# Two raw image buffers with packing spread over the steps, normalisation on VectorE, and routed rows that carry their shares

## The diff under test

Raw images get two buffers on different partitions, so an image is loaded two iterations ahead. The eight packing operations of an iteration (`pack`) are placed two in step 0, none in step 4 and one in every other step. The three normalisations (`normalise`) leave ScalarE, which took a scale and a shift that GpSimd had prepared, for VectorE (`normalised`, which subtracts the mean and multiplies), and the gain and offset of the first one are merged into its two passes. A scattered row is 192 wide: 128 features and the token's 64 shares; the scatter waits for both. The operations that picked six gains per token out of the shares (`match`, `gains`) are gone; in the slot stage, y is multiplied by the share of the tile's expert as it leaves PSUM, and the last phase only adds six gathered rows.

```diff
+PACKS = ((0, 1), (2,), (3,), (4,), (), (5,), (6,), (7,))
...
-XROOM = 6
+XROOM = 8
...
-        image = pixels[0:48].rearrange("p (t x) -> p t x", x=GRID * PS)
+        image = [pixels[64 * q:64 * q + 48].rearrange("p (t x) -> p t x", x=GRID * PS) for q in range(2)]
...
-        x_slots = nc.dram_tensor("x_slots", [EXPERTS * STRIDE, 128], F32, kind="Internal").ap()
+        x_slots = nc.dram_tensor("x_slots", [EXPERTS * STRIDE, ROW], F32, kind="Internal").ap()
...
-            load_image(0)
+            load_image(0, 0)
+            load_image(1, 1)
...
-            sp.wait_ge(pack_done, At(sp, 0).nth(0, 7, 8))
-            load_image(1)
...
                     if n >= XROOM:
-                        sp.wait_ge(xg_t, n - XROOM + 1)
+                        sp.wait_ge(ye_read, n - XROOM + 1)
...
-            def normalise(n, dst, src):
-                for j in range(4):
-                    last = go(dst[:, j, :], src[:, j, :], ACT.Identity, bias=shift[:, n, j:j + 1],
-                              scale=rstd[:, n, j:j + 1])
-                return last
...
-                    if s == 0 and on(1):
-                        act.wait_ge(shift_ready[0], v[1])
-                        act.wait_ge(h0_shifted, v[2])
-                        normalise(0, z, bank[0:T, 1, :].rearrange("p (j d) -> p j d", j=4)).then_inc(z_ready, 1)
...
-                        if on(-1):
-                            act.wait_ge(image_in, at.images(-1))
-                            act.wait_ge(conv_done, v[1])
-                            pack(at, 0, 0).then_inc(pack_done, 1)
...
-                    if s == 5 and on(-1):
-                        pack(at, 1, 0).then_inc(pack_done, 1)
-                        pack(at, 1, 1).then_inc(pack_done, 1)
...
-                        if on(-1):
-                            pack(at, 3, 0).then_inc(pack_done, 1)
-                            pack(at, 3, 1).then_inc(pack_done, 1)
+                    if on(-1):
+                        if s == 0:
+                            act.wait_ge(image_in[at.par(-1)], at.images(-1))
+                            act.wait_ge(conv_done, v[1])
+                        for n in PACKS[s]:
+                            pack(at, n // 2, n % 2).then_inc(pack_done, 1)
...
+            def normalised(n, dst, src):
+                for j in range(4):
+                    last = V.tensor_scalar(dst[:, j, :], src[:, j, :], mv[:, n, j, 0:1], rstd[:, n, j:j + 1],
+                                           ALU.subtract, ALU.mult)
+                return last
...
+                        if on(1):
+                            dve.wait_ge(rstd_ready[0], v[1])
+                            dve.wait_ge(h0b_ready, v[2])
+                            for j in range(4):
+                                last = V.scalar_tensor_tensor(h0[:, j, :], bank[0:T, 1, 128 * j:128 * j + 128], mv[:, 0, j, 0:1],
+                                                              lng_sb[:], ALU.subtract, ALU.mult)
+                            last.then_inc(z_ready, 1)
...
-            V.tensor_tensor(z[:], z[:], lng_sb[:].unsqueeze(1).to_broadcast([T, 4, 128]), ALU.mult
-                                            ).then_inc(z_scaled, 1)
+                            for j in range(4):
+                                last = V.scalar_tensor_tensor(h0[:, j, :], h0[:, j, :], rstd[:, 0, j:j + 1], lnb_sb[:],
+                                                              ALU.mult, ALU.add)
+                            last.then_inc(h0_shifted, 1)
...
+                    if s == 3 and on(1):
+                        dve.wait_ge(rstd_ready[1], v[1])
+                        dve.wait_ge(xn1_t, v[2])
+                        normalised(1, xn1, h0).then_inc(xn1_ready, 1)
...
-                    if s in (3, 4, 5, 6) and at.sparse(5):
-                        j = s - 3
...
-                        for c in range(TOPK):
-                            last = V.scalar_tensor_tensor(match[:, c, :], key_e[:, j, :], six[:, j, c:c + 1],
-                                                          share_tok[:, j, 0:EXPERTS], ALU.is_equal, ALU.mult,
-                                                          accum_out=gains[:, j, c:c + 1])
...
-                    V.tensor_copy(y_e[:, t % 3, :], bank[:, 6 + t % 2, 0:TILE]).then_inc(ye_read, 1)
+                    expert = dve.value_load(expert_of[0:1, t:t + 1], min_val=0, max_val=EXPERTS - 1)
+                    for h in range(2):
+                        last = V.tensor_scalar(y_e[:, t % 3, 128 * h:128 * h + 128], bank[:, 6 + t % 2, 128 * h:128 * h + 128],
+                                               xg[:, t % XROOM, bass.ds(expert + (ROW * h + 128), 1)], None, ALU.mult)
+                    last.then_inc(ye_read, 1)
...
-                            for j in range(4):
-                                w = WIDTH[j]
-                                to = 4 * EXPERTS + 8 * j + n
-                                last = V.scalar_tensor_tensor(sum_sb[q][0:w, j, :], yg[0:w, q, TOPK * j + n, :],
-                                                              keys[0:w, (c - 1) % 4, to:to + 1], sum_sb[q][0:w, j, :],
-                                                              ALU.mult, ALU.add)
+                            V.tensor_tensor(sum_sb[q].rearrange("p j d -> p (j d)"), sum_sb[q].rearrange("p j d -> p (j d)"),
+                                            yg[:, q, 4 * n:4 * n + 4, :].rearrange("p j d -> p (j d)"), ALU.add
+                                            ).then_inc(combined, 1)
...
-                G.tensor_scalar(neg_mean[:, n, :], mv[:, n, :, 0], -1.0, None, ALU.mult)
...
-                G.tensor_tensor(shift[:, n, :], neg_mean[:, n, :], rstd[:, n, :], ALU.mult).then_inc(shift_ready[n], 1)
...
                 if lo == 0:
-                    hold(pool, index_ready, at.v[k])
+                    pool.wait_ge(index_ready, at.v[k])
+                    hold(pool, share_tok_ready, at.v[k])
...
-                                         xn2[at.ring(k)][0:w, j, :], None,
+                                         rows[at.ring(k)][0:w, j, :], None,
```

More of the change, by code:

```diff
@@ L46 @@
 TILE = 256
+ROW = 128 + 64
 TILES = (SPARSE * PAIR * TOPK + EXPERTS * (TILE - 1)) // TILE
@@ L144, in vit_layer @@
         h1 = [sb(f"h1{q}", [T, 4, 128]) for q in range(2)]
-        xn2 = [sb(f"xn2{q}", [T, 4, 128]) for q in range(RING)]
+        rows = [sb(f"rows{q}", [T, 4, ROW]) for q in range(RING)]
+        xn2 = [t[:, :, 0:128] for t in rows]
+        share_tok = [t[:, :, 128:ROW] for t in rows]
         xT2 = [sb(f"xT2{q}", [128, COLS]) for q in range(2)]
-        before_f = xn2[0][:].rearrange("p j d -> p (j d)")[:, 0:2 * T].rearrange("p (a b) -> p a b", a=2)
+        before_f = rows[0][:].rearrange("p j d -> p (j d)")[:, 0:2 * T].rearrange("p (a b) -> p a b", a=2)
         logit = sb("logit", [T, 4, EXPERTS])
@@ L158, in vit_layer @@
         slot = sb("slot", [T, 4, EXPERTS])
-        share_tok = sb("share_tok", [T, 4, 128])
         counts = sb("counts", [T, EXPERTS])
-        key = sb("key", [T, 4 * EXPERTS + 4 * 8])
-        key_e = key[:, 0:4 * EXPERTS].rearrange("p (j e) -> p j e", j=4)
-        gains = key[:, 4 * EXPERTS:].rearrange("p (j k) -> p j k", j=4)
+        key = sb("key", [T, 4 * EXPERTS])
+        key_e = key[:].rearrange("p (j e) -> p j e", j=4)
         first_slot = sb("first_slot", [T, EXPERTS])
@@ L180, in part @@
             return room[:, slot_room[-2]:slot_room[-1]].rearrange("p (s n) -> p s n", s=n)
-        xg = part(TILE, XROOM)
+        xg = part(2 * ROW, XROOM)
         xgT = part(TILE, 2)
@@ L205, in late @@
             return dead[0][0:rows, dead[1] - width:dead[1]]
-        keys = late(T, 4 * (4 * EXPERTS + 32)).rearrange("p (c n) -> p c n", c=4)
+        keys = late(T, 4 * 4 * EXPERTS).rearrange("p (c n) -> p c n", c=4)
         silu_b = q_sb[0][:, 0, 0:PAIR]
@@ L237, in vit_layer @@
         pair_of = outT[:].rearrange("p a n -> p (a n)")[0:1, 0:TILES].bitcast(I32)
+        expert_of = late(1, TILES).bitcast(I32)
         wanted = heads[:, 0:TILES]
@@ L243, in vit_layer @@
         y_sb = xT1
-        out_sb = [z, h0]
+        out_sb = [heads_tok[:].rearrange("p j h d -> p j (h d)"), h0[:]]
         consts_in = sem("consts_in")
@@ L248, in vit_layer @@
         presets = sem("presets")
-        image_in = sem("image_in")
+        image_in = sems("image_in", 2)
         h1_kept = sems("h1_kept", 2)
@@ L275, in vit_layer @@
         rstd_ready = [per_pair(f"rstd_ready{n}") for n in range(3)]
-        shift_ready = [per_pair(f"shift_ready{n}") for n in range(3)]
         z_ready = per_pair("z_ready")
-        z_scaled = per_pair("z_scaled")
         h0_shifted = per_pair("h0_shifted")
@@ L314, in vit_layer @@
         summed = several_per_pair("summed", 5)
-        keyed = several_per_pair("keyed", 3)
+        keyed = several_per_pair("keyed", 2)
         index_ready = per_pair("index_ready")
-        matched = several_per_pair("matched", 4)
+        key_ready = per_pair("key_ready")
```

(85 more changed lines are left out.)

34 lines of the change are left out of this document (3 added, 31 removed).

## What the kernel has to compute

```python
tok = concat([main, xl, xr, yu, yd])            # stride-16 patches of the image and of its four shifts
h = layernorm(tok) * ln_g + ln_b                 # class token in front: 197 tokens of 128 features
h = h + attention(layernorm(h))                  # 8 heads of 16
...
n = layernorm(h)
topk_p, topk_i = top_k(softmax(n @ router_w.T + bias), 6)
topk_p = topk_p / (sum(topk_p) + 1e-9)
shared = sum(silu(n @ gate_s) * (n @ up_s) @ down_s) / 2
sparse = sum over the 6 chosen e, in capacity: topk_p[e] * (silu(n @ gate_e) * (n @ up_e) @ down_e)
out = h + shared + sparse
```

## The kernel as it stood

| | us |
|---|---|
| median of 3 runs | 2841.47 |
| lowest, highest | 2834.44, 2841.59 |
| the profiled execution, its own time | 2844.68 |
| its span in the trace | 2842.9 |
| busy in the span: PE, PEld (weight load) | 2443.7, 1609.6 |
| busy in the span: DVE (VectorE), ACT (ScalarE), POOL (GpSimd) | 1731.3, 1395.9, 1304.7 |

### Profiler output for the unedited kernel

The page is one execution under the profiler, slowest core; times in us unless marked ns, Lnnn a source line. Parts: engine busy times, 40 slices in busy tenths (PEclk is TensorE's granted clock), DMA queues, the critical chain, the costliest instruction groups (busy, mean ns, idle before and its releaser), DMA issues. The chain is left out here.

```text
span 2842.9 us, 52999 instructions
## 1 busy us (share of the span) xinstructions
PE 2443.7 (86%) x14435; PEld 1609.6 (57%) x14435; DVE 1731.3 (61%) x5659; ACT 1395.9 (49%) x2443; POOL 1304.7 (46%) x1606
## 2 busy tenths in 40 slices
PE   2788888888888888888950999999999999999999
PEld 1454555555555555555640888888555555555555
DVE  3356776766767676565750444444577777777764
ACT  4676676766767677676620444444222222222222
POOL 0015666666666664110110222222477777777710
PEclk8688777777777777887865999999999999999999
DMA  7224434344343442322003444444555565556542
GB/s 158 32 28 73 73 65 75 62 74 75 62 76 62 73 75 48 49 37 38 19 30 115 142 153 152 152 153 153 165 156 156 151 162 151 161 156 156 147 122 77
DMA packets 265844, 288.82 MB, mean 102 GB/s; under 512 B 49809, under 2 KB 246662, under 8 KB 265176
## 3 DMA queue, kind: packets, MB, share of 16 engines
q1 hardware_dynamic: 227160, 237.34, 35.6%
q0 software_dynamic: 38400, 48.19, 6.9%
HBM read 195.63 MB, written 90.01 MB: 100 GB/s over the span
## 5 line engine op out<-in xcount | busy, mean ns | idle before, releaser
L1540 POOL DMA_INDIRECT room<-y_slots,index x480 | 552.4, 1151 | 175.2 <-issue 172.2
L1476 POOL DMA_INDIRECT x_slots<-xn,index x480 | 483.1, 1006 | 175.1 <-issue 175.1
L1083 ACT ACTIVATE room<-bank 128x394 f32<-128x394 f32 x396 | 197.6, 499 | 598.1 <-PE bank L888 578.6
L643 PE MATMUL bank<-q_sb,k_sb 32*99 32x197 f32 x2048 | 296.4, 416 | 184.6 <-ACT probT L962 184.6
L937 ACT ACTIVATE room<-room 48x784 f32<-48x784 f32 x256 | 390.4, 1525 | 19.3 <-DMA room<-in_x 16.0
L1152 DVE TENSOR_REDUCE negm<-bank 99x4 f32<-99x788 f32 x256 | 249.6, 975 | 207.8 <-PE bank L631 207.7
L1390 DVE TENSOR_TENSOR room<-room,bank 128x394 f32<-128x394 f32 x396 | 222.6, 562 | 241.8 <-PE bank L890 236.5
L888 PE MATMUL bank<-x_now,gu_sb 128*128 128x394 f32 x792 | 328.0, 496 | 3.9 <-DMA x_now<-x_keep 3.9
L962 ACT ACTIVATE probT<-bank 99x788 f32<-99x788 f32 x256 | 211.8, 827 | 238.2 <-PE bank L643 235.9
L890 PE MATMUL bank<-x_now,gu_sb 128*128 128x394 f32 x792 | 327.4, 495 | 0.0
L868 PE MATMUL bank<-room,down_sb 128*128 128x394 f32 x792 | 326.5, 494 | 0.0
(11 more groups left out here) (188 smaller groups left out, 4019.8 us busy)
## 6 DMA issues: line engine op xcount, KB each, us to landing
room<-shares SPq DMA_DIRECT2D x768, 98.5 KB
room<-in_x SPq DMA_DIRECT2D x192, 196.0 KB
room<-x_slots SPq DMA_DIRECT2D x248, 128.0 KB, 2.1
y_slots<-room SPq DMA_DIRECT2D x248, 128.0 KB, 2.0
x_slots<-room SPq DMA_DIRECT2D x64, 128.0 KB, 1.7
x_slots<-xn,index POOLq DMA_INDIRECT x480, 2.4
room<-y_slots,index POOLq DMA_INDIRECT x480
h_keep<-h SPq DMA_DIRECT2D x32, 198.0 KB
```

The source lines that it names most:

```text
L643: last = mm(bank[0:T, 5 + n, NTOK * kt:NTOK * kt + NTOK], k[32 * r:32 * r + 32, g, j:j + T], q[32 * r:32 * r + 32, g, NTOK * b:NTOK * b + ...
L1476: G.indirect_dma_start(x_slots, bass.IndirectOffsetOnAxis(ap=index[at.ring(k)][0:w, j, c:c + 1], axis=0), xn2[at.ring(k)][0:w, j, :], None ...
L1540: G.indirect_dma_start(yg[0:w, c % 2, n, :], None, y_slots, bass.IndirectOffsetOnAxis(ap=index_y[c][0:w, j, n % TOPK:n % TOPK + 1], axis=0 ...
```

## Forecast, written ahead of the run

The prediction took TensorE's waits for ScalarE's late exponentials, and the half clock after them, to bound the first phase. Its sum was 2841 - 234 + 20 = 2627, rounded to 2630 us, with a range of 2510 to 2770 us.

## Timing with the edit

| | before | after |
|---|---|---|
| median, us | 2841.53 (4 runs) | 2625.91 (4 runs) |
| lowest, highest | 2834.44, 2844.55 | 2613.31, 2629.08 |
| the profiled execution, its span | 2844.68, 2842.9 | 2626.58, 2624.5 |
| busy in the span: PE, DVE, ACT, POOL | 2443.7, 1731.3, 1395.9, 1304.7 | 2286.7, 1749.4, 1261.9, 1248.9 |

A forecast was written before the change was run, and what follows sets the result against it.

The forecast's parts named there:

- the gain of the first phase: First phase: 6.5 us saved in each of 36 iterations, 234 us in all.
- the allowance for the other stages: Slot stage, wider zero tails and two images loaded ahead of the constants at the start: 20 us set against the gain.
- What bounds the first phase: First phase: TensorE has least slack and stops only for ScalarE's exponentials, late behind packing and normalisation; 6.5 us per iteration.
- The clock behind the waits: First phase: after long waits TensorE runs at 1.2 GHz for 11.2 us of an iteration, costing about 5.6 us more.
- How much of the 12 us per iteration comes back: First phase: up to 12 of 44 us per iteration hang on late exponentials; 6.5 us of them were expected back.
- The new wait: First phase, step 0: ScalarE's two packings there may make a new short wait; no size given.
- its rival: First phase: VectorE, held behind GpSimd, delays maxima 3 us beyond the saving per iteration; near 2950 us; slower by over 0.3%: 0.09.
- The slot stage: Slot stage: stays bound by TensorE despite two scalings for one copy on VectorE and wider tiles; within the 20 us allowed.
- VectorE's sum in the first phase: First phase: VectorE loses 24 matches and gains sixteen short operations, roughly even.
- The dense phase: Dense phase: TensorE runs at full clock, so relieving VectorE there gives nothing.

## Review

### Why the prediction's total was right, and which of its steps were not

The time predicted was 2630 us and the time measured 2625.91 us. The total agrees more closely than its terms do: the gain of the first phase was forecast 43 us too small, and the allowance for the other stages about 38 us too small. That the two misses nearly cancel is luck.

**What bounds the first phase: right.** The prediction said that TensorE, the engine with least slack, stops there only where ScalarE's exponentials come late, because packing and normalisation stand in front of them. With both parts put back in the changed kernel, the first phase took 1468.9 us against 1209.9 us, and PE waited 98.8 us for exponentials between 400 and 1100 us, as before (102.6 us) and unlike the changed kernel (16.9 us). This is the main cause of the measured outcome: 259.0 of the 276.8 us that the first phase lost. The old places of the packing alone cost 70.6 us, the normalisation on ScalarE alone 125.5 us. Two points were missing. The prediction had the spreading take a packing from steps 5 and 7, while it takes one from steps 4 and 6 too. And moving the normalisation also takes two small operations per normalisation off GpSimd: with the normalisation alone put back, an iteration with scatters took 39.7 us instead of 35.9, and GpSimd's work and gaps filled 501.1 of 500 us, so there its queue and not ScalarE's set the pace.

**The clock behind the waits: right in kind, too small in size.** In the kernel before, two long waits of an iteration, 2.2 and 3.3 us, were followed by stretches at a granted clock of 0.50, that is at 1.2 GHz. The prediction counted 11.2 us of them; they lasted 10.0 and 5.2 us, 15.2 us in all, and so cost about 7.6 us and not 5.6. In the iteration read after the change one is left, 9.8 us (711.2 to 721 us) behind the one wait of 2.9 us. Between 400 and 1100 us the mean granted clock rose from 0.77 to 0.93. The Trainium skill, "TensorE: Matmul & The Clock Gate", Part 1 (The HAM clock gate), says that the gate has only these two levels; the stretches read at 0.50 and 1.00 agree. The same section of the Trainium skill puts the penalty of the ramp under 1% of a typical kernel's span. Here the half-clock stretches of one iteration of the kernel before, 15.2 us at half speed, cost about 7.6 of 44.4 us, and the measurement decides.

**How much of the 12 us per iteration comes back: mis-sized.** The prediction let up to 12 of an iteration's 44 us hang on late exponentials and counted on 6.5 us of them back in each of 36 iterations, 234 us; the first phase lost 276.8 us, 7.7 us per iteration by the same count. The mean hides two different results. The iterations without scatters fell from 43.0 to 31.7 us, 11.3 us, nearly all of the 12 (14.1 us with the clock's 7.6). Those with scatters fell from 44.4 to 35.9 us, 8.5 us, because they meet another bound: 24 scatters of 1.0 us with gaps of 0.3 us, and three roots, fill GpSimd for 35.7 us.

**The new wait: right that there is one, wrong about where.** The prediction expected it behind ScalarE's two packings in step 0, and gave VectorE's waiting for GpSimd's roots no price; PE's wait for exponentials is nearly gone (0.7 us in the iteration read). It appeared where the prediction had put its rival, by which VectorE, held up behind GpSimd, would make the kernel slower: VectorE, in program order, stands behind GpSimd's roots (24.6 us for the second normalisation and 18.5 us for the first between 400 and 1150 us), and PE stands behind VectorE (2.9 us in the iteration read, with a half-clock stretch after it). Over 400 to 1100 us PE waited 38.7 us for VectorE's third normalisation, its longest wait, and 17.5 us for the first, against 16.9 us for exponentials. The rival had let this cost 3 us per iteration more than is saved; it cost less than is saved, and 8.5 us per iteration remained.

**The slot stage: the step that failed.** The prediction held that TensorE would go on setting its pace, with two scalings for one copy on VectorE and wider tiles, and allowed 20 us for this, for wider zero tails and for the start. The stage grew from 439.6 to 497.3 us, 57.7 us, and TensorE was busy for 351.0 of 400 us in it, where before it was for 379.5; the tails took 75.3 against 74.8 us, and the later start, with the first convolution at 34.2 instead of 24.8 us, is part of the first phase's number. This is part of the chain that ended last after the change, 1500 to 1520 us (start, us, what):

```profile
1500.59 0.03 DVE room L1351
...
1500.67 0.48 DVEq L1358
...
1501.19 0.19 DVEq L1358
...
1501.85 0.35 DVE room L1360
1502.22 0.33 SPq L543
...
1503.32 2.87 DMA room<-x_slots
...
1506.23 0.44 PE bank L833 x2
```

VectorE's queue spends 0.67 us on the register load (L1358), then the weighting of y ends (L1360), then the store of y leaves (L543), and only behind that store, in the same program order, the load that the next transposes wait for. That load lands 2.87 us later. With the store one tile later in that order the slot stage took 433.1 us and the kernel 2565.34 us. Without the register load the stage took 470.0 us, with a plain copy of y 465.9 us. So about 27 us are the register load's, which the prediction did not count among VectorE's work; the 4 us between the two runs are too few to be put down to the second operation, as the two kernels' times (2598.77 and 2598.33 us) do not differ. The other 26 us stay with the plain copy. They are not the tile buffers' longer hold, whose own wait in the issuing order was 0.3 us there; what the traces leave is loads of 192 KB that land after 2.6 us instead of 2.1, and no run tested these alone. The prediction had weighed VectorE's two scalings and the wider tiles against TensorE's pace, but not looked at which DMA stands behind VectorE's signal. The Trainium skill, "DMA: Bandwidth & Descriptors", Latency and other measured facts, gives a floor of about 600 ns for a `tensor_load`; on VectorE's queue the load took 304 ns at the median here (0.48 us in the chain above, 607 ns at most), mostly below that floor, and with the register operation behind it, 190 ns, it still cost 27 us over 248 tiles.

**VectorE's sum in the first phase: roughly right.** The sixteen operations of 99 x 128 took 0.34 us each, 5.5 us per iteration, for 24 matches (5.2 us) and two passes of 0.68 us removed. The matches cost the path little: with packing and normalisation put back and no matches, an iteration with scatters took 43.3 us, against 44.4 us in the kernel before.

**The dense phase: right.** It took 842.0 us against 841.8 us; VectorE's fewer additions changed nothing where TensorE runs at full clock throughout.

### What to carry to other kernels

An engine that feeds the busiest one in lockstep is judged by the order of its work within a step, not by its busy share: moving 4.8 us of normalisation and spreading eight packings shortened an iteration from 43.3 to 35.9 us with scatters and from 44.1 to 31.7 us without. A wait avoided is worth more than its length: the waits of 2.2, 3.3 and 2.9 us read here were each followed by 5 to 10 us at half clock. When a stage speeds up, look for the queue that fills next; here it was GpSimd's, at 24 scatters per iteration. Before lengthening an operation on an engine with slack, follow its signal: if a load stands behind that signal in an issuing queue, the loss is paid there, and one tile more distance in the order can buy it back (7 tiles instead of 6 took the kernel from 2625.91 to 2565.34 us).

### What was not expected of the hardware

An indirect scatter of 99 rows took GpSimd 1.0 us whether its rows were 512 or 768 bytes (1006 and 1000 ns on the mean), with a gap ahead of it of 0.37 and 0.31 us on the mean between 300 and 800 us, so the wider rows cost the scatter's issue nothing. Writing 64 zero tails took 74.8 us at 128 KB and 75.3 us at 192 KB each: what took the time there was issuing them, 1.1 us each, not their bytes.
